# Cross-attention in fp32: another order of the first maxima, and another order of the last outputs

## The edit

At the start, two instead of three "fk" items stand in `first`; then come four maxima, "fk" 2, four maxima and "fk" 3 (before: "fk" 2, four maxima, "fk" 3). All that follows keeps its own counts of maxima, so each later item has four more maxima ahead of it, and 68 instead of 64 are taken ahead of the first score tile. Twelve warm-up transposes stand behind "fk" 1 instead of four there and twelve behind "fk" 2. The first shift is placed before the wait for the stored values. At the end, ScalarE copies the last unit's output in four parts of 128 columns, each with its own count; one residual matmul (`keep(2)`) goes ahead of the last product, one behind it, and two behind the sixteen turns, where three stood ahead of the turns and one behind them.

```diff
@@ -88,9 +88,9 @@
 
 
 SOON, MAXIMA_SOON, MAXIMA_LATER = 2 * KPIECES, 2, 4
-FIRST_KEYS = KPIECES - 1
+FIRST_KEYS = 2
 WARM_UP = 48
-WARM_BEHIND = {("pq", 0, HALVES - 1): 12, ("fk", 0, 0): 4, ("fk", 0, 1): 4, ("fk", 0, 2): 12}
+WARM_BEHIND = {("pq", 0, HALVES - 1): 12, ("fk", 0, 0): 4, ("fk", 0, 1): 12}
 
 
 
@@ -130,8 +130,9 @@
         later = ([("pk", 0, 0, j) for j in range(KPIECES)] + [("gk", 0, j) for j in range(KPIECES)]
                  + [("pv", 0, j) for j in range(VPIECES)] + [("pk", 0, 1, j) for j in range(KPIECES)])
         start = len(self.items)
-        self.take_maxima(QTILES)
-        self.add([("fk", 0, FIRST_KEYS)])
+        for j in range(FIRST_KEYS, KPIECES):
+            self.take_maxima(QTILES)
+            self.add([("fk", 0, j)])
         for n, it in enumerate(later):
             self.take_maxima(MAXIMA_SOON if n < SOON else MAXIMA_LATER)
             self.add([it])
@@ -479,9 +481,9 @@
             load_kq(0, 1)
             sp.wait_ge(act_took, took(plan.at["pv", 0, VPIECES - 1]))
             store_v(0)
+            place_shift(0)
             sp.wait_ge(v_written, 16)
             load_v(0, 0)
-            place_shift(0)
             load_v(0, 1)
             sp.wait_ge(k_written[1], 16 * KQ_STORES)
             sp.wait_ge(keys_ones[2], 1)
@@ -786,7 +788,6 @@
             ctx_high(2)
             take_first(plan.at["fk", 0, 1])
             ctx_high(3)
-            take_first(plan.at["fk", 0, 2])
             act.wait_ge(wv_loaded, 16)
             act.activation(wparts[HI][:, 2, :, :], w_in[:, 2], ACT.Copy).then_inc(weights_hi, 1)
             for n in plan.ahead:
@@ -832,7 +833,12 @@
                 if g == 0 and b:
 
                     act.wait_ge(item_made, plan.at["o", b - 1, QTILES - 1] + 1)
-                act.activation(o_out[:, g, :], o_bank, ACT.Copy).then_inc(o_copied, 1)
+                if s < TILES - 1:
+                    act.activation(o_out[:, g, :], o_bank, ACT.Copy).then_inc(o_copied, 1)
+                    return
+                for t in range(QTILES):
+                    cols = slice(t * P, (t + 1) * P)
+                    act.activation(o_out[:, g, cols], o_bank[:, cols], ACT.Copy).then_inc(last_out, 1)
 
             for s in range(0, plan.wide_from, 2):
                 exps(s, 0)
@@ -1200,6 +1206,9 @@
                                    start=(kt == 0), stop=(kt == KTILES - 1))
                 mm.then_inc(pv_done, 1)
 
+            def keep(t):
+                pe.matmul(sums[t], ident[:, :], y[:, t, :], start=True, stop=False)
+
             pe.wait_ge(ident_made, 1)
 
             def warm(count):
@@ -1246,17 +1255,18 @@
                 scores_of_pair(s, 0)
                 scores_of_pair(s, 1)
                 times_v(s - 1)
+            pe.wait_ge(resid_ready, QTILES * BATCHES)
+            keep(2)
             times_v(TILES - 1)
 
-            pe.wait_ge(resid_ready, QTILES * BATCHES)
-            for t in range(QTILES - 1):
-                pe.matmul(sums[t], ident[:, :], y[:, t, :], start=True, stop=False)
-            pe.wait_ge(o_copied, UNITS)
+            keep(0)
             for t in range(QTILES):
+                pe.wait_ge(last_out, t + 1)
                 for g in range(GROUPS):
                     mm = pe.transpose(ring[t][:, g * P:(g + 1) * P], o_out[:, g, t * P:(t + 1) * P], ident[:, :])
                 mm.then_inc(last_turned, 1)
-            pe.matmul(sums[QTILES - 1], ident[:, :], y[:, QTILES - 1, :], start=True, stop=False)
+            keep(1)
+            keep(3)
 
             def turn_back(t):
                 pe.wait_ge(last_normed, t + 1)
```

More of the change, by code:

```diff
@@ L354, in xattn_kernel @@
         out_written = sem("out_written")
+        last_out = sem("last_out")
         last_turned = sem("last_turned")
```

## The program it belongs to

```python
q_ = (q @ Wq + bq).reshape(b, lq, N_HEAD, qh)
k_ = (k @ Wk + bk).reshape(b, lv, N_HEAD, qh)
v_ = (v @ Wv + bv).reshape(b, lv, N_HEAD, vh)
scores = jnp.einsum('bqhd,bkhd->bhqk', q_, k_) / np.sqrt(qh).astype(jnp.float32)
attn = jax.nn.softmax(scores, axis=-1)
out = jnp.einsum('bhqk,bkhd->bqhd', attn, v_).reshape(b, lq, V_DIM)
out = out @ Wo + bo
x = q + out
mu = jnp.mean(x, axis=-1, keepdims=True)
var = jnp.mean(jnp.square(x - mu), axis=-1, keepdims=True)
return (x - mu) / jnp.sqrt(var + LN_EPS) * ln_g + ln_b
```

## Baseline

| what | value |
|---|---|
| time, median of 3 runs | 1287.74 us (1287.55 to 1293.14) |
| the profiled execution, its own time | 1286.38 us |
| its span | 1284.6 us |
| TensorE busy | 1253.4 us (98%) |
| VectorE busy | 1087.4 us (85%) |
| ScalarE busy | 982.5 us (76%) |
| GpSimd busy | 418.0 us (33%) |
| 20.70 to 44.00 us: TensorE, VectorE, GpSimd busy | 21.53, 18.11, 15.73 us |
| 90 to 660 us: TensorE, VectorE, ScalarE busy | 564.74, 496.45, 450.12 us |
| 1262.00 to 1284.60 us: TensorE, VectorE, ScalarE busy | 14.99, 7.95, 8.73 us |

### One profiled run, no edit

The page is one execution under the profiler, slowest core; times in us unless marked ns, Lnnn a source line. Parts: engine busy times, 40 slices in busy tenths (PEclk is TensorE's granted clock), DMA queues, the critical chain, the costliest instruction groups (busy, mean ns, idle before and its releaser), DMA issues.

```text
span 1284.6 us, 22857 instructions
## 1 busy us (share of the span) xinstructions
PE 1253.4 (98%) x8636; PEld 598.3 (47%) x8636; DVE 1087.4 (85%) x1972; ACT 982.5 (76%) x1894; POOL 418.0 (33%) x351
## 2 busy tenths in 40 slices
PE   8999999999999999999999999999999999999987
PEld 7644544444444454444544454444544445444323
DVE  6799789898889878998789978889788987899942
ACT  5367788777887778877787777877788777887885
POOL 5652205442072510816026340543307251021301
PEclk9999999999999999999999999999999999999999
DMA  6667273825645264732739237373463617362100
GB/s 182 199 157 175 56 159 96 150 101 101 153 93 126 86 131 123 142 87 86 144 106 185 86 78 159 95 150 102 96 158 79 124 34 136 118 133 37 35 1 17
DMA packets 49334, 143.67 MB, mean 112 GB/s; under 512 B 13604, under 2 KB 16164, under 8 KB 49220
## 3 DMA queue, kind: packets, MB, share of 16 engines
q1 hardware_dynamic: 34248, 101.94, 35.4%
q0 software_dynamic: 14832, 40.27, 12.5%
q10 hardware_dynamic: 144, 0.00, 0.0%
HBM read 87.84 MB, written 53.35 MB: 110 GB/s over the span
## 4 chain that ended last, share of the span: by engine, by line
PE 88%; DVE 6%; ACT 4%; issue 2%; POOL 0%; DVEq 0%; POOLq 0%; ACTq 0%
PE psum L1198 29%; PE psum L1164 27%; PE psum L1070 9%; PE psum L1125 7%; PE psum L1102 6%; DVE mx L919 5%; PE psum L1077 2%; PE psum L1145 2%; PE psum L1091 2%; ACT probs L808 2%; ACT probs L817 2%; PE psum L1132 1%; PE psum L1207 1%; PE psum L1115 1%; PE psum L1082 1%
## 5 line engine op out<-in xcount | busy, mean ns | idle before, releaser
L919 DVE TENSOR_REDUCE mx<-psum 128x1 f32<-128x512 f32 x1536 | 970.3, 683 | 123.6 <-PE psum L1070 123.2
L808 ACT ACTIVATE probs<-psum 128x512 f32<-128x512 f32 (+1 forms) x1592 | 838.0, 600 | 192.0 <-PE psum L1164 190.1
L1164 PE MATMUL psum<-qrys,keys 50*128 50x512 f32 (+1 forms) x1592 | 548.7, 437 | 6.6 <-ACT probs L808 5.8
L1070 PE MATMUL psum<-keys,qrys 48*128 48x512 f32 x1536 | 528.2, 437 | 5.1 <-DVE negT L952 1.5
L1164 PEld LDWEIGHTS psum<-qrys,keys 50*128 50x128 f32 (+1 forms) x1592 | 253.2, 181 | 413.8 <-ACT probs L808 377.3
L1198 PE MATMUL psum<-probs,vals 128*17 128x512 f32 (+1 forms) x3328 | 437.9, 598 | 3.5 <-ACT probs L817 1.0
L1070 PEld LDWEIGHTS psum<-keys,qrys 48*128 48x128 f32 x1536 | 241.9, 185 | 24.2 <-DVE mx L919 8.0
L586 POOL TENSOR_TENSOR high<-whole,zero 128x1604 fp32r<-128x1604 f32 (+1 forms) x21 | 53.2, 2535 | 480.4 <-ACT whole L758 450.7
L1198 PEld LDWEIGHTS psum<-probs,vals 128*17 128x17 f32 (+1 forms) x3328 | 55.1, 95 | 135.8 <-issue 107.2
L615 POOL TENSOR_TENSOR rstd<-mv,eps 128x1 f32<-128x1 f32 x32 | 6.5, 203 | 286.6 <-DVE mv L970 215.5
L1102 PE MATMUL psum<-ctxT,wparts 128*128 128x402 f32 (+1 forms) x384 | 87.5, 363 | 3.9 <-DVE negT L952 3.7
(11 more groups left out here) (104 smaller groups left out, 633.6 us busy)
## 6 DMA issues: line engine op xcount, KB each, us to landing
keys<-kparts SPq DMA_DIRECT2D x62, 401.0 KB, 9.1
vunits<-v_stage SPq DMA_DIRECT2D x8, 1768.0 KB, 6.0
vals<-vunits SPq DMA_DIRECT2D x32, 442.0 KB, 4.9
keys<-kparts SPq DMA_DIRECT2D x62, 200.5 KB, 8.0
kparts<-high POOLq DMA_DIRECT2D x15, 802.0 KB, 8.2
kparts<-whole POOLq DMA_DIRECT2D x15, 802.0 KB, 10.2
ctx_in<-in_ctxT SPq DMA_DIRECT2D x7, 1604.0 KB, 6.7
qrys<-qparts SPq DMA_DIRECT2D x62, 128.0 KB, 9.1
```

The lines of the kernel that those rows point to most:

```text
L808: act.activation(probs[0:rows, s % PBUFS, h * BANK:(h + 1) * BANK], s_bank[n % SBANKS][0:rows, :], ACT.Exp, scale=SCALE).then_inc(probs_re ...
L919: dve.tensor_reduce(mx[u % 2][:, i, p, t, c:c + 1], bank, AX.X, ALU.max).then_inc(dve_took, 1)
L1070: mm = pe.matmul(bank, qrys[g][rows, p, t * P:(t + 1) * P], keys[g][rows, p, c * BANK:(c + 1) * BANK], start=True, stop=True)
L1164: pe.matmul(s_bank[n % SBANKS][0:w, :], keys[g][rows, p, kt * P:kt * P + w], qrys[g][rows, p, :], start=True, stop=True).then_inc(scores_r ...
```

## Timing with the edit

Change in run time: +1.5%.

The changed kernel took 1309.28 us (median of four executions, 1303.47 to 1313.62) against 1287.78 us: the ratio is 1.0154, with a 95% interval of 1.0097 to 1.0211. The change made the kernel slower by about 21 us.

The account below looks back on a forecast made before the run. The prediction took TensorE as the limit in the long middle and chains at start and end. Its terms, 4.2 - 1.2 + 3.5 - 0.5 = 6.0 us, gave 1293.7 us, shaded to 1293 us, with 1288.5 to 1296 us.

Parts of the forecast that it names:

- the sum, 6.0 us: Whole kernel: 4.2 us lost at the start, 1.2 given back, 3.5 lost to bank waits, 0.5 gained at the end.
- The start: Up to the first score tile: four more early maxima and a new wait were to make it 4.2 us later in all.
- a stall of some 3 us: Before the second head pair's first maxima, ahead of the first "pv": TensorE idles some 3 us until GpSimd's corrections end.
- The first "pk": At the start, at 24.12 us before: it was to start 1.3 us later, and "gk" with it.
- The middle: Long middle: turns move by four maxima, so 14 waits for a turn's bank instead of 7, costing 3.5 us more.
- Four maxima fewer in the loop: Long middle: four maxima fewer remain, at a quarter to a third of a microsecond of TensorE each, giving back 1.2 us.
- The end: Around the last product: one residual product of 0.52 us moves ahead of it into a wait, gaining 0.5 us.

## Looking back

### Why the prediction was wrong

The forecast was 1293 us with a range of 1288.5 to 1296 us; the kernel took 1309.28 us. The direction was right, and the size was less than a third of what came.

The main cause is the lead of four maxima. The change takes four maxima more ahead of the first "pk" and lets every later item keep its own count, so all side items stand four maxima later in TensorE's order. The kernel before with such a lead alone, put in ahead of the first "pv", took 1310.4 us against 1289.33 us (ratio 1.015, interval 1.0115 to 1.0185). The changed kernel with no maxima ahead of its first two "pk" items, which takes the lead out again and leaves all the rest in, took 1287.41 us (ratio 0.9987, interval 0.9964 to 1.0009).

The step that failed is the sum, 6.0 us, in which two terms stood at nothing.

One is a wait. The lead also brings the maxima of a unit earlier against the load of its queries, which is issued as long after the first score tile as before. TensorE waited 4.6 us for it in three places, 2.6 us of that near 105 us.

The other, and the larger, is TensorE's clock. The sum set TensorE's work at durations of the kernel before, all of them at full clock, and took new pauses as costing their own length. In the changed kernel's profile the clock was at half speed for some 38 us ahead of the end, and the span was 26.9 us above that of the kernel before. With throw-away transposes run in the early pauses of the changed kernel, one traced execution kept its clock (mean 0.999): with every wait of the change in place, its span was 11.6 us above before, twice the forecast sum, and its 1298.01 us already lay above the range. So of the loss of 26.9 us some 11.6 us are waits, and some 15.3 us come with the fallen clock, directly or through what a slower TensorE delays. This split rests on one traced execution of each kernel, and how much falls on the clock differs between executions: those of the changed kernel were 1303.47 and 1305.31 us at a mean clock of 0.991, and 1313.25 and 1313.62 us at 0.985.

The other terms had the right mechanism. The start was forecast 4.2 us later, with a stall of some 3 us for GpSimd's corrections ahead of the first "pv". The stall measured 3.74 us. In the execution with transposes and a full clock the first score tile was 4.9 us late; in the changed kernel it was 10.5 us late, with the clock at a mean of 0.74 from 20 to 60 us. The first "pk", forecast 1.3 us later, came 2.4 us later there.

The middle, forecast at 3.5 us more of bank waits, came out to the count: the turns' banks were waited for 14 times instead of 7, for 3.7 us more. Four maxima fewer in the loop were to give back 1.2 us; in the execution with a full clock the lateness shrank by 0.4 us over the last 25 tiles, and no more of it was seen.

The end, forecast at 0.5 us less, measured 12.21 us instead of 12.65 us from the last product with the values to the end of the last vector step.

Two things stay open. Why the clock also falls near 1255 us in the changed kernel is not settled: it falls with a pause of 1.11 us, but the kernel before pauses there for 1.2 us (at 1233 us) and keeps its clock. And which of the pauses has to go for the clock to stay is not settled either: filling the early ones kept it in one traced execution, while two others of the same kernel had a mean clock of 0.982 and 0.984.

### What to carry to other kernels

When work is moved to an earlier hole in a fixed list, ask whether everything behind it shifts against its loads, its buffers and the other engines' results; if the later counts are lowered by as much, only the hole is filled. Price a new pause of TensorE with the clock that may fall behind it, and read the granted clock before the waits: more busy time for the same instructions is its sign. When executions differ by more than the effect sought, a trace of the stretch that was edited (12.65 us to 12.21 us here) tells more than the time.

### What the runs showed of the hardware

The granted clock fell at short pauses: in the changed kernel behind one of 1.18 us (a mean of 0.74 from 20 to 40 us) and behind one of 2.62 us (0.83 from 100 to 120 us), and in the kernel before with the lead of four maxima alone at one of 1.89 us (0.57 from 44 to 48 us). Such a pause was not enough by itself: the kernel before waited 1.2 us for VectorE at 1233 us and had 1.00 from 1230 to 1270 us. And once it fell without one. In the kernel before with the new ending alone it fell to a mean of 0.53 between 60 and 80 us, and from 20 to 60 us that execution has no pause over 0.6 us. TensorE had been busy for 18.52 of the 20 us ahead of the fall, at 1.00, just as in the profile of the kernel before, whose clock then stayed at 1.00. The kernel before itself took 1286.17 us in one execution at a mean clock of 0.999 and 1293.75 us in another at 0.990. The Trainium skill (page "TensorE: Matmul & The Clock Gate", section "What's actually happening") says that the gate does not start afresh with a kernel, so that the same kernel can meet it differently from run to run; the scatter of these times agrees with that, and no run here shows that it is the reason.
